# Low parts of ten slots from PSUM on VectorE, one group unjoined, and a new order of steps in a two-layer kernel

## The diff under test

- The plain values of ten slots (`DIRECT`, the slots whose low part stands in VectorE's list) are written back to ps_hid instead of to SBUF; high and low part read them there, and the next up product into that bank waits for the low part instead of for SiLU. VectorE makes these ten low parts (one before), GpSimd the other 21 (30 before). The last slot is as before.
- The turned rows of turn_x1 (but for group 0) and turn_y are scaled in place in ps_T, and high and low part read them there; the next turn waits for the low part.
- Group 1 goes, like group 0, into the output product as two parts without a join (`UNJOINED`).
- The sum behind the rotation (`add_swing`) and the join of groups 2 and 3 (`join_turned`) are steps of their own: on GpSimd for add_swing:0, add_swing:2 and join_turned:2, on VectorE for the others.
- The first down product of a phase waits for its own group's bank instead of for both.
- The order of the loads and of all four lists is another; of the lists, the early parts of TensorE's, VectorE's and GpSimd's are shown.

```diff
...
+    UNJOINED = 2
...
             if q == Q - 1:
                 return back[:, 0, :, :], x1T_hi[:, 0, :, :], x1T_lo[:, 0, :, :]
+            if DIRECT[q]:
+                return ps_hid[:, q % 2, :, :], hid_hi[:, q % RING, :, :], hid_lo[:, q % RING, :, :]
             return hid[:, q % RING, :, :], hid_hi[:, q % RING, :, :], hid_lo[:, q % RING, :, :]
 
...
         LOADS = in_order("""
-            cols:0 x:0 past:0 win:0 x:1 gate_rows:0 wout:0 gain_rows:0 const:0 win_rows:0 past:1 wgate:0 x:2
-            coup:0 x:3 w1:0 later_rows:0 w2:0""")
+            cols:0 x:0 past:0 const:0 gate_rows:0 x:1 win:0 past:1 win_rows:0 gain_rows:0 x:2 coup:0 w1:0
+            x:3 wgate:0 wout:0 w2:0 later_rows:0""")
         TENSOR = in_order("""
-            warm:0 beta_bias:0 warm:1 warm:2 turn_x:0 warm:3 beta:0 turn_spiral:0 turn_spiral:1
-            turn_spiral:2 turn_spiral:3 spiral_total:0 past_sum:0 past_sum:1 turn_x:1 state_of_offset:0
-            past_sum:2 past_sum:3 gate_product:0 state:0 couple:0 beta:1 turn_x:2 warm:4 out:0
-            gate_product:1 beta:2 turn_x:3 gate_product:2 out:1 beta:3 turn_x1:0 gate_product:3 up:0 up:1
-            turn_x1:1 out:2 up:2 down:0 down:1 up:3 up:4 up:5 out:3 down:2 turn_x1:2 up:6 down:3 up:7
-            turn_x1:3 down:4 down:5 down:6 up:8 up:9 up:10 down:7 up:11 down:8 up:12 down:9 up:13 turn_y:0
...
+            warm:0 warm:1 turn_x:0 beta_bias:0 turn_spiral:0 turn_spiral:1 turn_spiral:2 turn_spiral:3
+            turn_x:1 beta:0 spiral_total:0 past_sum:0 past_sum:1 past_sum:2 past_sum:3 beta:1 couple:0
+            state_of_offset:0 state:0 gate_product:0 warm:2 out:0 turn_x:2 gate_product:1 beta:2 turn_x:3
+            out:1 gate_product:2 beta:3 turn_x1:0 gate_product:3 up:0 up:1 up:2 up:3 out:2 turn_x1:1 down:0
+            down:1 up:4 up:5 out:3 down:2 up:6 turn_x1:2 down:3 down:4 up:7 down:5 turn_x1:3 down:6 down:7
+            up:8 up:9 up:10 up:11 up:12 down:8 down:9 down:10 up:13 turn_y:0 down:11 down:12 up:14 turn_y:1
...
         VECTOR = in_order("""
             split_frequency:0 angles:0 angles:1 x_variance:0 powers:0 cosine:0 norm_first:0 spiral:0
-            x_variance:1 past_variance:0 turn_by_chunk:0 offsets:0 turn_by_chunk:1 x_mean:1 past_stats:0
-            past_stats:1 past_variance:1 x_variance:2 offset_share:0 x_variance:3 rotate_in:0
-            low_gate_rows:0 past_dots:0 x_mean:2 x_mean:3 x_ratio:0 x_ratio:1 scan:0 turn_back:0 rotate_in:1
-            scan:1 turn_back:1 first_tile:0 join_turned:1 first_tile:1 first_shift:0 rotate_in:2
-            first_shift:1 first_residual:1 x1_variance:1 low_x1:0 x1_mean:1 scan:2 turn_back:2 join_turned:2
-            x_ratio:2 rotate_in:3 scan:3 low_x1:1 first_residual:2 x1_variance:2 x_ratio:3 turn_back:3
-            join_turned:3 x1_mean:2 first_residual:3 x1_variance:3 dequantise:0 x1_mean:3 low_x1:2
-            second_residual:0 low_x1:3 dequantise:1 half_result:0 second_residual:1 dequantise:2 y_mean:0
...
+            x_variance:1 turn_by_chunk:0 offsets:0 past_variance:0 x_mean:1 turn_by_chunk:1 past_stats:0
+            past_stats:1 past_variance:1 low_gate_rows:0 rotate_in:0 offset_share:0 x_variance:2
+            x_variance:3 x_mean:2 past_dots:0 rotate_in:1 scan:0 add_swing:1 turn_back:0 x_mean:3 scan:1
+            x_ratio:0 turn_back:1 first_tile:0 first_tile:1 rotate_in:2 first_shift:0 x_ratio:1
+            first_residual:1 first_shift:1 x1_variance:1 rotate_in:3 low_x1:0 scan:2 add_swing:3 x1_mean:1
+            x_ratio:2 scan:3 turn_back:2 turn_back:3 first_residual:2 low_x1:1 x1_variance:2 join_turned:3
+            dequantise:0 x1_mean:2 x_ratio:3 first_residual:3 x1_variance:3 dequantise:1 x1_mean:3
+            second_residual:0 low_x1:2 low_hidden:7 low_x1:3 dequantise:2 second_residual:1 half_result:0
+            half_result:1 dequantise:3 y_mean:0 y_mean:1 low_hidden:12 low_y:0 low_hidden:14 low_hidden:15
+            low_y:1 second_residual:2 second_residual:3 half_result:2 low_hidden:19 rest_of_z:0 y_mean:2
...
         POOL = in_order("""
-            x_factor:0 x_factor:1 past_factor:0 weight_rows:0 past_factor:1 x_factor:2 x_inner:0 x_inner:1
-            x_factor:3 low_wup:0 x_inner:2 x_inner:3 low_wup:1 first_factor:0 low_wup:2 low_wup:3
-            first_factor:1 low_wdown:0 low_wdown:1 x1_factor:1 low_hidden:0 low_hidden:1 low_wdown:2
-            low_hidden:2 x1_factor:2 low_hidden:3 low_wdown:3 mlp_offset:0 mlp_offset:1 x1_factor:3
-            low_hidden:4 low_hidden:5 low_hidden:6 low_hidden:7 mlp_offset:2 x2_factor:0 low_hidden:8
-            low_hidden:9 low_ffn:0 y_factor:0 low_hidden:10 x2_factor:1 mlp_offset:3 low_hidden:11
...
+            x_factor:0 x_factor:1 past_factor:0 weight_rows:0 x_inner:0 x_inner:1 past_factor:1 add_swing:0
+            x_factor:2 x_factor:3 low_wdown:0 first_factor:0 low_wup:0 low_wup:1 first_factor:1 add_swing:2
+            low_wup:2 low_wup:3 low_wdown:1 x1_factor:1 x_inner:2 x_inner:3 join_turned:2 low_hidden:0
+            low_hidden:1 low_hidden:2 mlp_offset:0 low_wdown:2 x1_factor:2 low_wdown:3 low_hidden:3
+            low_hidden:4 x1_factor:3 low_hidden:5 low_hidden:6 mlp_offset:1 x2_factor:0 x2_factor:1
+            low_hidden:8 low_hidden:9 low_hidden:10 y_factor:0 y_factor:1 low_hidden:11 low_ffn:0 low_ffn:1
...
         FACTOR = order_of(POOL, ("x_factor", "past_factor", "x1_factor", "x2_factor", "y_factor", "z_factor"))
         INNER = order_of(POOL, ("x_inner", "y_inner"))
         EMPTIED = order_of(VECTOR, ("half_result", "result"))
+
+        DIRECT = [("low_hidden", q) in VECTOR for q in range(Q - 1)] + [False]
+
+        def wait_low(engine, q):
+
+            engine.wait_ge(direct_done if DIRECT[q] else low_done, sum(DIRECT[k] == DIRECT[q] for k in range(q + 1)))
 
         block = ctx.enter_context(nc.Block())
 
...
                                         row("mlp_b2").unsqueeze(1).to_broadcast([P, ST, D]),
                                         ALU.add).then_inc(x1b_done, 1)
 
+            def add_swing(g):
+                pool.wait_ge(rot_in, g + 1)
+                nc.gpsimd.tensor_tensor(turned_in[:, g, :], turned_in[:, g, :], swing[:, :],
+                                        ALU.add).then_inc(swung[g], 1)
+
+            def join_turned(g):
+                b = g % 2
+                pool.wait_ge(back_made, g - UNJOINED + 1)
+                nc.gpsimd.tensor_tensor(back[:, b, 0, :], back[:, b, 0, :], back[:, b, 1, :],
+                                        ALU.subtract).then_inc(turned[g], 1)
+
             def low_hidden(q):
                 pool.wait_ge(act_done, q + 1)
                 if q >= RING:
...
                 for _ in range(WARM):
                     nc.tensor.matmul(ps_acc[:, 0, 0, :], idle_rows[:, 0:P], idle_rows[:, :], start=True, stop=True)
 
+            def T_free(name, g):
+
+                n = TURN[name, g]
+                if n == 1:
+                    return
+                before = [step for step in TURN if TURN[step] == n - 1][0]
+                if before in LOW and before != ("turn_x1", 0):
+                    pe.wait_ge(T_lod, LOW[before])
+                else:
+                    pe.wait_ge(T_read, n - 1)
+
             def turn_rows(name, g, src, ready, count):
-                n = TURN[name, g]
-                if n >= 2:
-                    pe.wait_ge(T_read, n - 1)
+                T_free(name, g)
                 pe.wait_ge(ready, count)
                 for k in range(KT):
                     for t in range(ST):
...
 
             def first_turn(_):
 
-                n = TURN["turn_x1", 0]
-                if n >= 2:
-                    pe.wait_ge(T_read, n - 1)
+                T_free("turn_x1", 0)
                 for t in range(ST):
                     pe.wait_ge(x2n_done if t == ST - 1 else first_made, 1)
                     for k in range(KT):
...
                     pe.wait_ge(wout_made, 1)
                 else:
                     pe.wait_ge(gated, g)
-                pe.wait_ge(turned, g + 1)
-                parts = [(0, wout), (1, wout_back)][:2 if g == 0 else 1]
+                pe.wait_ge(turned[g], 1)
+                parts = [(0, wout), (1, wout_back)][:2 if g < UNJOINED else 1]
                 for t in range(ST):
                     for k, weight in parts:
                         last = nc.tensor.matmul(ps_out[:, t, :], back[:, b, k, t * P:(t + 1) * P], weight[:, :],
...
                 else:
                     w_hi, w_lo, a_hi, a_lo, turn = fup_hi, fup_lo, yT_hi, yT_lo, "turn_y"
                 if q >= 2:
-                    pe.wait_ge(slot_read, q - 1)
+                    if DIRECT[q - 2]:
+                        wait_low(pe, q - 2)
+                    else:
+                        pe.wait_ge(slot_read, q - 1)
                 if s == 0 and kind == "ffn":
                     pe.wait_ge(ffn_lod, KT)
                 if q in (0, 2):
...
                 kind, groups, s = SLOT[q]
                 if q < SLOTS:
```

(100 more changed lines are left out.)

26 lines of the change are left out of this document (removed).

## What the kernel has to compute

```python
x = x + _layernorm(attn(_layernorm(x)))        # attn: see below
x = x + _layernorm(ffn(_layernorm(x)))
# attn(x):
xn = _layernorm(x, n1_g, n1_b)
beta = xn @ in_proj_w.T                        # K = 64 complex values a token
c = scan over tokens: c[t] = sigmoid(log_decay) * exp(i*frequency) * c[t-1] + beta[t]
c = coupling applied per head to the real and the imaginary part
h = sigmoid(xn @ gate_w.T + gate_b) * ([c.real, c.imag] @ out_proj_w.T)
x = x + h
x2 = _layernorm(x, n2_g, n2_b)
x = x + silu(x2 @ mlp_w1.T + mlp_b1) @ mlp_w2.T + mlp_b2      # 256 -> 1024 -> 256
# ffn(x): layer norm, 256 -> 1024 -> 256 with silu, weights dequantised from int32 by group
#         scales; returns x + 0.5 * z
```

## Where the time went without the edit

| | before |
|---|---|
| time, median of 3 runs | 155.1 us |
| profiled execution: time, span of its slowest core | 154.61 us, 152.8 us |
| TensorE busy | 131.7 us (86%) |
| VectorE busy | 107.9 us (71%) |
| ScalarE busy | 96.5 us (63%) |
| GpSimd busy | 96.5 us (63%) |
| 30 low parts of slots on GpSimd (L529) | 39.1 us, 1307 ns each |
| chain that ended last | PE 51%, DVE 20%, issue 11%, POOL 7% |

### Its profile

How to read it: one execution, slowest core, us unless ns; L and a number is a source line. 1 busy time by engine, 2 the same in 40 slices (tenths; PEclk the granted TensorE clock), 3 DMA queues, 4 the chain that set the end, 5 groups by cost and what they waited for, 6 DMA issues and landing times.

```text
span 152.8 us, 2629 instructions; the slowest of 8 cores (149.2 to 152.8 us)
## 1 busy us (share of the span) xinstructions
PE 131.7 (86%) x876; PEld 119.1 (78%) x876; DVE 107.9 (71%) x350; ACT 96.5 (63%) x194; POOL 96.5 (63%) x97
## 2 busy tenths in 40 slices
PE   2089999996978961999999989999999999999950
PEld 1066998874768951999988888988988999999950
DVE  3998999999899998558459791127942059854872
ACT  4384597943599261179494977946396648648920
POOL 2037276229635559175599999799968456429490
PEclk9999999999999997589999999999999999999997
DMA  7799971001840002400090000000000000000033
GB/s 90 217 310 302 337 189 77 0 0 17 350 182 4 2 0 86 189 0 4 2 270 4 0 4 0 0 0 0 6 0 2 0 0 4 0 0 4 0 149 125
DMA packets 3837, 11.19 MB, mean 73 GB/s; under 512 B 560, under 2 KB 1392, under 8 KB 3056
## 3 DMA queue, kind: packets, MB, share of 16 engines
q1 hardware_dynamic: 3680, 10.90, 23.0%
q10 hardware_dynamic: 144, 0.13, 0.3%
HBM read 9.98 MB, written 1.05 MB: 72 GB/s over the span
## 4 chain that ended last, share of the span: by engine, by line
PE 51%; DVE 20%; issue 11%; POOL 7%; DMA 4%; ACT 3%; SPq 1%; DVEq 0%; POOLq 0%; ACTq 0%
PE ps_hid L557 5%; PE ps_hid L558 5%; PE ps_hid L556 5%; POOL hid_lo L529 4%; DMA win_raw<-win 4%; PE ps_acc L556 3%; PE ps_acc L557 3%; PE ps_acc L558 3%; DVE back L1251 3%; PE ps_T L574 2%; PE ps_hid L678 2%; POOL rows_g L520 2%; DVE swing L1217 2%; PE ps_gate L556 2%; DVE scanned L1237 2%
## 5 line engine op out<-in xcount | busy, mean ns | idle before, releaser
L529 POOL TENSOR_TENSOR hid_lo<-past,hid_hi 128x512 fp32r<-128x512 f32 x30 | 39.1, 1307 | 18.2 <-ACT hid_hi L797 18.1
L797 ACT ACTIVATE hid_hi<-past 128x512 fp32r<-128x512 f32 x31 | 19.6, 632 | 1.0
L987 ACT ACTIVATE past<-ps_hid,cols_sb 128x256 f32<-128x256 f32 x30 | 12.5, 468 | 10.3 <-PE ps_hid L558 9.7
L990 ACT ACTIVATE past<-ps_hid,cols_sb 128x512 f32<-128x512 f32 x16 | 10.9, 683 | 11.0 <-PE ps_acc L558 4.9
L556 PE MATMUL ps_hid<-x1T_hi,wup_hi 128*128 128x256 f32 (+1 forms) x48 | 15.8, 330 | 0.0
L557 PE MATMUL ps_hid<-x1T_lo,wup_hi 128*128 128x256 f32 (+1 forms) x48 | 15.4, 320 | 0.0
L558 PE MATMUL ps_hid<-x1T_hi,wup_lo 128*128 128x256 f32 (+1 forms) x48 | 15.4, 320 | 0.0
L556 PE MATMUL ps_hid<-yT_hi,fup_hi 128*128 128x256 f32 (+1 forms) x46 | 14.9, 323 | 0.0
L557 PE MATMUL ps_hid<-yT_lo,fup_hi 128*128 128x256 f32 (+1 forms) x46 | 14.8, 322 | 0.0
L558 PE MATMUL ps_hid<-yT_hi,fup_lo 128*128 128x256 f32 (+1 forms) x46 | 14.8, 322 | 0.0
L444 POOL TENSOR_TENSOR s_factor<-s_var,minus_half 128x2 f32<-128x2 f32 x7 | 6.9, 985 | 8.4 <-DVE s_var L1044 8.4
(11 more groups left out here) (269 smaller groups left out, 456.8 us busy)
## 6 DMA issues: line engine op xcount, KB each, us to landing
scales<-s SPq DMA_DIRECT2D x2, 1024.0 KB, 6.5
x_in<-x_own SPq DMA_DIRECT2D x4, 256.0 KB, 7.5
past<-x_past SPq DMA_DIRECT2D x2, 512.0 KB, 6.9
wup_raw<-w SPq DMA_DIRECT2D x1, 1024.0 KB, 11.0
wdown_raw<-w SPq DMA_DIRECT2D x1, 1024.0 KB, 15.4
wup_raw<-q SPq DMA_DIRECT2D x1, 1024.0 KB, 4.9
wdown_raw<-q SPq DMA_DIRECT2D x1, 1024.0 KB, 4.7
out<-rows_g SPq DMA_DIRECT2D x3, 256.0 KB, 2.5
```

Source lines behind the costliest of these rows:

```text
L529: nc.gpsimd.tensor_tensor(low, plain, high.bitcast(F32), ALU.subtract).then_inc(low_done, 1)
L797: return nc.scalar.activation(dst, src, ACT.Identity, scale=scale, bias=bias)
L987: last = nc.scalar.activation(plain[:, h, :], hidden(q, h), ACT.Silu, bias=bias[:, m:m + 1])
L990: last = nc.scalar.activation(plain.rearrange("p b n -> p (b n)"), ps_hid[:, q % 2, :, :].rearrange("p b n -> p (b n)"), ACT.Silu, bias=bi ...
```

## Timing with the edit

Run time went down by 5.7%.

The changed kernel takes 146.45 us (median of 4 runs, 145.89 to 146.59) against 155.26 us; the ratio is 0.9428, 95% interval 0.9383 to 0.9472, so 8.8 us less. The profiled execution took 145.89 us.

The account below looks back on a forecast made before the run. TensorE was taken as the bound from about 62 us, VectorE ahead of that while groups 2 and 3 pass the recurrence. Start 2.5, wait 3 and clock 1.5 sum to 7 us off 155.26: 148.2 us, range 144.5 to 153.

Parts of the forecast that it names:

- TensorE is full from 62 us on: From about 62 us to the end TensorE is always busy; savings ahead of that only slide its later work forward.
- 2 to 3 us for the start of the up products: Before the first up product: a shorter VectorE chain to group 0's first tile (32.04 us) starts them earlier; summed as 2.5.
- The 4.6 us of wait: TensorE's standstill before the third out product, with VectorE the bound: some 3 us of it should go.
- some 1.5 of 1.9: Ten microseconds behind the wait run at granted clock 0.81, costing about 1.9 us; some 1.5 should go.
- The low parts read PSUM, 0.69 us: On VectorE, beside the join moved to GpSimd for group 2: low parts read PSUM, where 128x512 takes 0.69 us.
- Nine low parts pay little themselves, but keep GpSimd from becoming the bound: Nine low parts taken from GpSimd: little gain, as TensorE is full there, but GpSimd is kept from becoming the bound.
- The way to a slower kernel: VectorE's fixed order: low_x1:1 behind first_residual:2, up:4 may wait 6 us, clock falls again: 158 us; slower 0.07.

## Review

### Why the prediction was right, and which terms were off

The forecast was 148.2 us, within 144.5 to 153, by 7 us taken off the path ahead of about 62 us; measured were 146.45 us and 8.8 us. Direction, size and place were right. Of the terms of the sum, the earlier start was too large and the wait too small, and they cancelled in part, which is luck. Of an earlier start 2.5 us, less waiting 3 and a better clock 1.5, the median core got 1.4, 4.4 and 1.3; outside the sum are 0.5 us in later work and about 1 us by which the slowest core came closer to the others.

**The main cause.** TensorE is no longer starved while groups 2 and 3 go through the recurrence on VectorE. Windows of the slowest core before (us, busy time of TensorE, its weight loads, VectorE, ScalarE and GpSimd, granted clock, DMA share, GB/s):

```profile
32.00:40.00 8.00, 6.68 (x34) 4.97 (x32) 7.56 (x23) 3.67 (x7) 6.09 (x6) 1.00 0.21 66
40.00:50.00 10.00, 8.47 (x62) 7.62 (x61) 9.24 (x27) 8.71 (x19) 4.41 (x5) 1.00 0.38 159
```

Between 40 and 72 us TensorE stood idle there for 6.1 us of the 32 (1.53 + 4.59 + 0 by its windows) and for 0.7 us after the change (0.31 + 0 + 0.37), and the clock, which was granted at 0.81 behind its longest wait, is granted in full. From the SiLU of slot 0 to that of slot 10 the median core took 35.6 us before and 29.9 after for the same work, 5.7 us less: 4.4 of idle time (5.0 to 0.6) and 1.3 of matmuls that the low clock had stretched. From slot 10 to slot 30 it took 59.5 us before and 59.0 after.

No single part of the change does it. The order of the steps without the new operations took 160.26 us (with the steps that the lists lacked put in by hand, low parts on GpSimd held TensorE up from slot 10 on), the operations without the order 153.57. Between slots 0 and 10 the two add up: 2.5 us by the order alone, 3.3 by the operations alone, 5.7 by both. Taken away one at a time, the sums and joins off VectorE were worth 4.8 us (151.21 us without them), the nine low parts off GpSimd 3.6 us (150.10 us, with GpSimd's list mended for it; 6.8 us without), the turned rows in PSUM 0.3 us (146.75 us), which lies within the intervals of the two ratios.

**That TensorE is full from 62 us on and that gains ahead of it only slide forward: right.** From slot 10 to slot 30 TensorE was idle for 0.63 of 59.5 us before and for 0.45 of 59.0 after, on the slowest core of each.

**"2 to 3 us for the start of the up products": too large.** Slot 0 comes 1.4 us earlier by the medians of the cores, and 0.4 us on the slowest core of each kernel (43.05 to 42.69). The count was right as far as the first tile: its product moved from 32.04 us to 29.64. Then it was lost on the fixed lists. The timelines of VectorE, GpSimd and TensorE after, one behind the other:

```profile
29.64 0.42 DVE L1325 SCALAR_TENSOR_TENSOR ps_out<-gate,ps_out 128x256 f32<-128x256 f32 x1
...
33.01 0.15 DVE L1337 TENSOR_SCALAR s_var<-s_mv 128x1 f32<-128x1 f32 x1
...
35.30 0.69 DVE L1311 SCALAR_TENSOR_TENSOR ps_out<-gate,ps_out 128x512 f32<-128x512 f32 x1 [0.30 <-PE ps_out L668]
...
36.82 0.21 DVE L1342 TENSOR_SCALAR s_shift<-s_mv,s_factor 128x1 f32<-128x1 f32 x1
...
32.05 2.51 POOL L505 TENSOR_TENSOR wup_lo<-wup_raw,wup_hi 128x512 fp32r<-128x512 f32 x2
34.50 0.58 POOL L470 TENSOR_TENSOR s_factor<-s_var,minus_half 128x1 f32<-128x1 f32 x1
...
38.21 0.60 PE L618 MATMUL ps_T<-const_sb,x2n 128*128 128x128 f32 x4
```

The second tile's variance is there at 33.16, its factor on GpSimd waits until 34.50 behind two low parts of weights, and its shift on VectorE until 36.82 behind the residual of group 1, which waits for TensorE. TensorE itself has no gap left there (8.00 of 8 us from 32 to 40, where it was 6.68), so the turn comes at 38.21, where it came at 38.23 before.

**The 4.6 us of wait, "some 3 should go": too small.** All of it went, and most of the 1.5 us ahead of the second out product too: 5.4 us of idle time on the slowest core, 4.4 on the median one, where the longest wait was 3.5 us. One move does away with the wait for the third out product: with the rotation back and the join of group 3 alone brought ahead of the residual of group 2, the kernel before took 152.09 us. But the idle time between slots 0 and 10 fell only from 5.0 to 4.0 us by it, as other steps then waited. That move with the joins taken off VectorE, all else in the old order, took 150.74 us; the 2.8 us between slots 0 and 10 that it lacks (33.2 against 30.45 for the change with the turned rows in SBUF) are the rest of the new order's. It has up:2 and up:3 ahead of the second out product and up:6 ahead of the turn of group 2; that these bridge the waits is argued from the lists, and no run moved them alone.

**The clock, "some 1.5 of 1.9": the mechanism was right, and the size for the median core.** The third out product (that of group 3) before, by the chain of waits, and after, by TensorE's timeline:

```profile
60.55 2.05 PE ps_out L640 x4
62.60 0.21 PE ps_acc L556
```

```profile
54.49 1.02 PE L668 MATMUL ps_out<-wout_sb,back 128*128 128x256 f32 x4
```

After 4.6 us without work the same four matmuls took twice as long, and the next ones of 256 columns 0.21 us each, where 0.12 lie between their starts at full clock. The Trainium skill, "TensorE: Matmul & The Clock Gate", section "What's actually happening", says that an idle array falls to half of its 2.4 GHz; the rows agree. The cores of the kernel before tell what this cost. On one core the clock stayed in full behind a wait of 3.5 us:

```profile
43.41:77.91 34.50, 29.26 (x219) 27.64 (x219) 27.86 (x68) 23.01 (x46) 24.35 (x19) 1.00 0.25 95
```

It was busy for 29.26 us between slots 0 and 10, as long as after the change. The median core was busy for 30.6 us at a mean clock of 0.95, the slowest for 31.57 at 0.91. So the low clock cost 1.3 us on the median core and 2.3 on the slowest, where the 1.9, read from 62 us on, left out that the third out product, ahead of 62 us, ran at the low level too.

**"The low parts read PSUM, 0.69 us": the duration was right, the gain was not.** Turned rows read in PSUM took 0.69 us where they had taken up to 1.71, and still 0.3 us is all that was lost when they went back to SBUF: they were not what TensorE waited for. What did pay of that term was the other half, the sums and joins on GpSimd and group 1 unjoined, at 4.8 us as they were put back: more than any term of the sum.

**"Nine low parts pay little themselves, but keep GpSimd from becoming the bound": right.** They gain little against the kernel before (59.5 to 59.0 us from slot 10 to 30), but with them back on GpSimd the new order loses 3.6 us, and 6.8 when they stand badly in its list.

**The way to a slower kernel** was that the low part of group 1's turned rows (low_x1:1) would come late behind the residual of group 2. It came at 50.50 us, and TensorE's waits do not name it. It did not happen with the joins on GpSimd; with them on VectorE a wait of 2.0 us for that very tile came up.

**What the forecast left out:** the spread of the cores. Before, the stretch from slot 0 to slot 10 took 32.7 to 37.7 us, by core, as the idle time (2.1 to 6.1 us) and the granted clock (1.00 to 0.91) differed; after, 29.88 to 29.94. The slowest core sets the time, and about 1 us of the 8.8 is that: it stood 1.65 us above the median span before and 0.6 after.

### What to carry to other kernels

Before moving work between engines, mark the stretch where the bounding engine starves, and place the steps that feed it ahead of those that only clean up: one moved pair gave 3.3 us here (1.6 to 5.0). Read a part's worth in its stretch before judging it by the total: the new order alone was 5.0 us slower than the old kernel and yet 2.5 us faster in the starved stretch, as low parts put into GpSimd's list by hand held TensorE up later. So test order and operations together, and take parts away one by one. In a fixed list a short step behind a long one (a low part of 1.3 us behind 4.7 us of weights) can cost the bounding engine more than the step's own work.

### What the runs showed of the hardware

Operations of VectorE with both inputs in SBUF took about three times as long beside large ones of GpSimd, and those with one input in PSUM did not. VectorE's timeline before shows the join of 128x256 of group 1 (that of group 3, at 59.04 us, took 1.37 us) and a half of group 3's rotation back, and GpSimd's what it did from 56 us on, beside that rotation and the join of group 3:

```profile
33.75 0.42 DVE L1257 TENSOR_TENSOR back<-back 128x256 f32<-128x256 f32 x1
...
56.15 2.86 DVE L1251 TENSOR_TENSOR back<-scanned,sin_t 64x256 f32<-64x256 f32 x2
```

```profile
56.06 1.26 POOL L529 TENSOR_TENSOR hid_lo<-past,hid_hi 128x512 fp32r<-128x512 f32 x1
57.28 1.45 POOL L501 TENSOR_TENSOR wdown_lo<-wdown_raw,wdown_hi 128x512 fp32r<-128x512 f32 x1
58.69 2.84 POOL L520 TENSOR_TENSOR rows_g<-rows_g,later_rows_sb 128x512 f32<-128x512 f32 x2
```

and after, a half of the rotations back of groups 2 and 3:

```profile
45.22 0.85 DVE L1294 TENSOR_TENSOR back<-scanned,sin_t 64x256 f32<-64x256 f32 x2
...
46.55 2.28 DVE L1294 TENSOR_TENSOR back<-scanned,sin_t 64x256 f32<-64x256 f32 x2
```

The 0.42 us began where GpSimd was idle (until 33.91, and then on a tile of one column), the 0.85 fell there (until 46.15), the 1.37, 2.86 and 2.28 where it worked on tiles of 128x256 and more in SBUF. The ten low parts of 128x512 with one input in PSUM, twice the columns of that join, took 0.68 to 0.69 us each in the change, four of them wholly beside such work of GpSimd. The Trainium skill, "SBUF — State Buffer", section "Who interferes with whom", says that a VectorE instruction with two SBUF inputs contends with a GpSimd one that reads SBUF, and that one with at most one SBUF input, outside the two-port modes, does not. The rows agree in both.
